# Cross-attention and expert layer: which engine lowers the scores by their maxima

## The chip, the cores and the metric

One Trainium2 chip, all eight cores, the same program on each. The metric is device microseconds of the slowest core. Per core there are TensorE (PE, its weight loads PEld), VectorE (DVE), ScalarE (ACT), GpSimd (POOL) and SyncE (SP), each with a queue of its own that is worked in order; semaphores hold an instruction until another engine has counted up.

## The reference

The layer is cross attention and then a mixture of experts. Only the attention matters here:

```python
q = rope(rms_norm(layernorm(x) @ Wq.T), ids)             # 16 heads of 128
k = rope(rms_norm(kv_in @ Wk.T), ids); v = kv_in @ Wv.T  # 4 heads; kv_in = context and x, 1536 rows
scores = einsum('bhqd,bhkd->bhqk', q, repeat(k, 4)) * SCALE
attn = softmax(scores) @ repeat(v, 4)
x = x + attn @ Wo.T
x = x + ffn(layernorm(x))        # sigmoid gate, top 2 of 8 experts, and a shared expert (sw1, sw2, sw3)
```

Each core takes 128 of the 1024 query rows and all 1536 keys of its batch.

## The kernel before

The program has three stages: keys, values and queries are projected (to about 115 us of the profile); attention (115 to 217 us); the experts (to 253 us). The change lies in the attention.

Attention runs `STEPS` = 48 steps: 4 groups `g` (one head of keys, four heads of queries, 512 columns), 12 key tiles `kt` of 128 in each, `s = 12 g + kt`. Every product of exact numbers is made of high and low halves, so a step has, on TensorE:

- `scores(s)`: three 512-column matmuls (L551 to L553) into `ps_s[s % 3]`, a ring of three PSUM banks;
- `shift(s)`: a fourth (L559), the matrix `minus` (all -1) times `diagm` (the maxima of the four heads on a diagonal), which takes the largest score of each query off every key's score. Its end counts `s_mm`;
- `values(s)`: three matmuls (L573, L574, L576) of the exponentials with the values. L573 waits for `ph_done`, L576 for `pl_done`.

ScalarE takes two exponentials of the scores, `p` (L907, full) and `ph` (L910, rounded); GpSimd makes `pl = p - ph` (L1059); VectorE adds `p` to a running sum in the PSUM bank `ps_acc` (L1259; the first addition of a group adds two tiles of `p`). TensorE's queue is a software pipeline, two steps deep: iteration `s` issues `scores(s + 2)`, `shift(s + 2)`, some maxima, `values(s)`. `scores(s + 3)` waits for `ph_done` of step `s`, since they share a bank.

Beside this, the maxima of the next group are found in pieces, 12 a group: a matmul (L531) into one of two banks `ps_m`, a reduction by VectorE (L1189). The matmul waits for the reduction of the piece but one before. `MAXIMA_IN` says how many go into each key tile's iteration: 12 in key tiles 0 to 7, and after key tile 8 VectorE's `shifts` (L1196, L350) makes the diagonal. Once a group, `sums` (L586) adds the running sums over the keys, ScalarE copies the group's output (L782, `oraw`, counted by `o_copied`; the next group's first `values` waits for it), `project_out` (L605) multiplies the four heads by Wo in iterations 3 to 6 of the next group, and VectorE adds each to `xres` (L1243, `add_head`, key tiles 4 to 7).

In spare places the shared expert's weights are split: 11 pieces `SW_AT` (eight of 128x384, three of 128x512): ScalarE copies the high half (L782), VectorE subtracts the low half (L1272). ScalarE waits for their transfers, `sw_loaded` (issued at L433, L434).

Of the kernel before, what the change touches and what calls it, by code (L numbers as in the profile page):

```python
# [14 lines left out]
H, KVH, HD = 16, 4, 128  # L15
# [34 lines left out]
for _p in PROJ:  # L50
    if _p[0] != "v":
# [22 lines left out]
SW_AT = {(1, 9): 0, (1, 10): 1, (1, 11): 8, (2, 9): 2, (2, 10): 3, (2, 11): 4,  # L74
         (3, 1): 5, (3, 2): 6, (3, 3): 7, (3, 5): 9, (3, 7): 10}
# [4 lines left out]
OUT_AT = 3  # L80

# [36 lines left out]


def build(nc, x, ctxt, pos, wk, wv, wq, wo, normw, inv_freq, ident, wexp, sw13, sw2, gate, expert_bias, before, out):  # L120
    with ExitStack() as top:
# [121 lines left out]
        W_OUT = REP * D  # L243
        experts = [part(at + e * W_EXP // 2, W_EXP // 2, BF16) for e in range(2)] + [
# [78 lines left out]
        part_sums = sem("part_sums")  # L323
# [52 lines left out]
        with nc.Block() as block:  # L376
# [67 lines left out]
            def _(pe):  # L444
# [335 lines left out]
            def _(act):  # L780
# [119 lines left out]
                for s in range(STEPS):  # L900
                    g, kt = divmod(s, KT)
                    act.wait_ge(s_mm, s + 1)
# [7 lines left out]
                    act.activation(ph[:, s % RING], ps_s[s % RING], ACT.Exp, scale=SCALE).then_inc(ph_done, 1)  # L910
                    if (g, kt) in SW_AT:
# [165 lines left out]
            def _(dve):  # L1077
# [168 lines left out]
                for s in range(STEPS):  # L1246
                    g, kt = divmod(s, KT)

                    if 1 <= kt and s < STEPS - 1:

                        dve.wait_ge(p_done, s + 1)
                        if s == 1:
                            dve.wait_ge(k_low, NU)
# [5 lines left out]
                        dve.tensor_tensor(acc[:, g % 2] if last else ps_acc, p[:, (s - 1) % RING] if kt == 1 else ps_acc,  # L1259
# [3 lines left out]
                    if g + 1 < KVH:  # L1263
                        for k in MAXIMA[kt]:
                            maxima(g + 1, k)
                        if kt == 8:
                            shifts(g + 1)
                    if (g, kt) in SW_AT:
                        n = SW_AT[g, kt]
                        plain, high, low = sw_piece(n)  # L1270
                        dve.wait_ge(sw_high_done, SW_ORDER.index(n) + 1)
                        dve.tensor_tensor(low, plain, high.bitcast(F32), ALU.subtract).then_inc(sw_low_done, 1)  # L1272
# [169 lines left out]
```

## Time and profile before

| what | us |
|---|---|
| median of the runs shown (3: 254.38 to 280.75) | 256.21 |
| the profiled execution, its own time | 254.62 |
| its span on the slowest core, core 7 | 252.8 |
| spans of the eight cores | 247.5 to 252.8 |

The span runs from a core's first instruction to its last; 1.8 us of the execution's time lie outside. TensorE's granted clock is 1.00 of full speed (2.4 GHz) throughout the attention. A matmul's row shows its length in the pipeline, 0.39 us for 512 columns; the next one starts 0.23 us after it, and that spacing is its cost. The rows of the other engines overlap their successors by some 0.1 us in the same way.

### The profile page before, as it was taken

The numbers are of one execution on the slowest core, as the hardware profiler recorded it, in microseconds if no ns is written. First come the engines' busy times: TensorE is split into PE (matmuls) and PEld (weight loads), VectorE is DVE, ScalarE is ACT, GpSimd is POOL, SyncE is SP. The second block draws the span as 40 slices with busy tenths as digits, with TensorE's granted clock in tenths as the row PEclk, the third lists the DMA queues.
The fourth block names the chain that finished last, engine by engine and source line by source line (L and its number), as shares of the span: only waits on it lengthen the run. The fifth ranks groups of instructions, "written<-read, shape, count | busy, mean of one in ns | idle before, by whom it ended". The sixth has DMA issues, their size and how long they took to land.

```text
span 252.8 us, 3901 instructions; the slowest of 8 cores (247.5 to 252.8 us)
## 1 busy us (share of the span) xinstructions
PE 237.9 (94%) x1244; PEld 189.4 (75%) x1244; DVE 179.0 (71%) x285; ACT 143.8 (57%) x403; POOL 152.9 (60%) x162
## 2 busy tenths in 40 slices
PE   7399979997998999998999999999999999999995
PEld 4277868885886888886888876787777667688884
DVE  2369798866839785688677576997698766377743
ACT  4266946478774968737556644665457756444220
POOL 1048999967988899614876654579446965222000
PEclk9779999999999999999999999999999999999999
DMA  6899516006000000005999900407999899800001
GB/s 159 170 290 288 137 41 181 29 3 249 0 1 3 0 0 0 4 0 158 194 215 219 282 15 4 166 0 120 157 153 223 173 146 155 167 0 3 0 3 41
DMA packets 8451, 26.22 MB, mean 104 GB/s; under 512 B 1392, under 2 KB 2032, under 8 KB 6768
## 3 DMA queue, kind: packets, MB, share of 16 engines
q0 software_dynamic: 1152, 9.44, 23.3%
q1 hardware_dynamic: 7280, 16.54, 21.4%
q8 instruction: 10, 0.16, 0.3%
q14 instruction: 9, 0.07, 0.1%
HBM read 35.15 MB, written 0.26 MB: 140 GB/s over the span
## 4 chain that ended last, share of the span: by engine, by line
PE 67%; POOL 11%; DVE 7%; DMA 7%; issue 3%; ACT 2%; SPq 2%; DVEq 0%; POOLq 0%; ACTq 0%
PE banks L576 4%; PE banks L463 4%; PE banks L469 4%; PE banks L472 4%; PE banks L701 4%; PE banks L531 4%; DMA kv_plain<-in_wv 4%; PE banks L552 4%; PE banks L553 4%; PE banks L551 4%; PE banks L605 4%; PE banks L574 4%; PE banks L573 4%; PE banks L559 4%; POOL work_plain L966 3%
## 5 line engine op out<-in xcount | busy, mean ns | idle before, releaser
L1059 POOL TENSOR_TENSOR work<-work_plain,work 128x512 fp32r<-128x512 f32 x48 | 63.1, 1320 | 34.0 <-ACT work L910 28.5
L907 ACT ACTIVATE work_plain<-banks 128x512 f32<-128x512 f32 x48 | 28.9, 601 | 37.0 <-PE banks L559 34.4
L1189 DVE TENSOR_REDUCE mx<-banks 128x1 f32<-128x512 f32 (+1 forms) x48 | 31.7, 685 | 17.3 <-PE banks L531 17.3
L463 PE MATMUL banks<-work 128*128 128x512 f32 x108 | 30.4, 402 | 1.1 <-ACT work L782 1.1
L469 PE MATMUL banks<-work 128*128 128x512 f32 x108 | 29.5, 392 | 0.3 <-DVE work L1132 0.3
L472 PE MATMUL banks<-work 128*128 128x512 f32 x108 | 29.2, 390 | 0.0
L910 ACT ACTIVATE work<-banks 128x512 fp32r<-128x512 f32 x48 | 28.7, 598 | 0.0
L1002 POOL TENSOR_TENSOR work_plain<-work_plain 128x512 f32<-128x512 f32 x16 | 24.2, 1514 | 3.3 <-ACT work_plain L843 1.6
L843 ACT ACTIVATE work_plain<-banks,rr 128x128 f32<-128x128 f32 x64 | 18.4, 378 | 10.5 <-POOL rr L993 9.3
L1259 DVE TENSOR_TENSOR banks<-banks,work_plain 128x512 f32<-128x512 f32 x35 | 24.0, 687 | 0.3
L469 PEld LDWEIGHTS banks<-work 128*128 128x128 f32 x108 | 20.2, 188 | 5.1 <-DVE work L1132 0.7
L551 PE MATMUL banks<-q,kv 128*128 128x512 f32 x48 | 24.0, 499 | 0.0
L463 PEld LDWEIGHTS banks<-work 128*128 128x128 f32 x108 | 20.0, 192 | 5.1 <-issue 1.5
L472 PEld LDWEIGHTS banks<-work 128*128 128x128 f32 x108 | 20.3, 188 | 4.4
L1163 DVE TENSOR_TENSOR work_plain<-work_plain 128x512 f32<-128x512 f32 x16 | 14.8, 924 | 9.4 <-PE banks L503 5.6
L831 ACT ACTIVATE work_plain<-banks 128x128 f32<-128x128 f32 x64 | 17.0, 297 | 5.7 <-PE banks L472 5.4
L576 PE MATMUL banks<-work,kv 128*128 128x512 f32 x48 | 19.3, 401 | 0.9 <-POOL work L1059 0.9
L782 ACT ACTIVATE kv<-banks 128x512 fp32r<-128x512 f32 x24 | 14.5, 620 | 9.1 <-PE banks L472 6.5
L573 PE MATMUL banks<-work,kv 128*128 128x512 f32 x48 | 19.0, 397 | 0.3 <-ACT work L910 0.3
L552 PE MATMUL banks<-q,kv 128*128 128x512 f32 x48 | 18.9, 395 | 0.0
L553 PE MATMUL banks<-q,kv 128*128 128x512 f32 x48 | 18.9, 394 | 0.0
L574 PE MATMUL banks<-work,kv 128*128 128x512 f32 x48 | 18.8, 393 | 0.0
(158 smaller groups left out, 528.5 us busy)
## 6 DMA issues: line engine op xcount, KB each, us to landing
kv<-in_wexp POOLq DMA_DIRECT2D x6, 1152.0 KB, 18.8
kv_plain<-in_wq SPq DMA_DIRECT2D x4, 1024.0 KB, 7.0
work_plain<-in_wo SPq DMA_DIRECT2D x4, 1024.0 KB, 10.4
work<-in_wexp POOLq DMA_DIRECT2D x2, 1152.0 KB, 23.7
q_plain<-in_ctxt SPq DMA_DIRECT2D x8, 256.0 KB, 3.7
work_plain<-in_sw SPq DMA_DIRECT2D x1, 1536.0 KB, 29.0
kv_plain<-in_wk SPq DMA_DIRECT2D x4, 256.0 KB, 5.8
kv_plain<-in_wv SPq DMA_DIRECT2D x4, 256.0 KB, 9.2
```

What stands on the lines that cost most here:

```text
L463: pe.matmul(ps, high[:, c], weights[:, 0, c], start=(c == 0), stop=False)
L469: pe.matmul(ps, high[:, c], weights[:, 1, c], start=False, stop=False)
L472: mm = pe.matmul(ps, low[:, c], weights[:, 0, c], start=False, stop=(c == DC - 1))
L551: pe.matmul(ps_s[s % RING], kh[:, g, keys], q[:, g, 0], start=True, stop=False)
L552: pe.matmul(ps_s[s % RING], kl[:, g, keys], q[:, g, 0], start=False, stop=False)
L553: pe.matmul(ps_s[s % RING], kh[:, g, keys], q[:, g, 1], start=False, stop=False)
L573: pe.matmul(ps_o, vh[:, g, keys], ph[:, s % RING], start=(kt == 0), stop=False)
L574: pe.matmul(ps_o, vl[:, g, keys], ph[:, s % RING], start=False, stop=False)
L576: pe.matmul(ps_o, vh[:, g, keys], pl[:, s % RING], start=False, stop=(kt == KT - 1)).then_inc(pv_mm, 1)
L907: act.activation(p[:, s % RING], ps_s[s % RING], ACT.Exp, scale=SCALE).then_inc(p_done, 1)
L1059: pool.tensor_tensor(pl[:, s % RING], p[:, s % RING], ph[:, s % RING].bitcast(F32), ALU.subtract)\
L1189: dve.tensor_reduce(mx[:, g % 2, heads[0]:heads[1], c:c + 1].rearrange("p h a -> p (h a)"), ps_m[max_bank(j)][:, 0:count * n].rearrange("p ...
```

## The change

Of the 48 steps 30 (`VEC_STEPS`) lose their shift matmul. VectorE lowers them instead: it adds a 128x512 tile that holds the negative maxima to the scores in PSUM, and ScalarE's `p` waits for `lowered` in those steps. The tile is made once a group: a fifth kind of matmul, `spread_maxima`, writes `minus` times `diagm` into the bank `ps_gr`, and ScalarE copies it to SBUF (`lowered_by`). The 36 maxima of groups 1 to 3 are laid out over steps 0 to 30 by a table by step. The low halves of the shared weights are made by GpSimd, and the pieces stand at other steps. ScalarE begins each running sum with a third exponential into `ps_acc`, so that VectorE's first addition reads one tile of `p`.

```diff
-MAXIMA_IN = (2, 2, 1, 2, 0, 1, 2, 2)
+MAXIMA_IN = (6, 0, 2, 0, 1, 1, 2, 0, 0, 0, 1, 2, 1, 2, 2, 0, 1, 2, 1, 0, 1, 0, 0, 2, 2, 2, 2, 0, 1, 1, 1, 0, 0, 0, 0, 0)
+SHIFT_AT = (8, 19, 31)
-SW_AT = {(1, 9): 0, (1, 10): 1, (1, 11): 8, (2, 9): 2, (2, 10): 3, (2, 11): 4,
-         (3, 1): 5, (3, 2): 6, (3, 3): 7, (3, 5): 9, (3, 7): 10}
+SW_AT = {(3, 3): 2, (1, 3): 9, (3, 4): 5, (3, 7): 4, (3, 5): 6, (2, 5): 3, (1, 11): 10, (2, 11): 0, (3, 11): 7, (1, 6): 1, (1, 5): 8}
+VEC_SHIFT = ((5, 6, 7, 8, 10, 11), (2, 3, 4, 5, 6, 7, 8, 9, 11), (2, 3, 4, 5, 6, 7, 8, 9, 11), (2, 5, 6, 7, 8, 9))
+MAX_SPREAD = 10
...
+        lowered_by = [oraw] + [kv_plain[:, 0, g % 2 * 512:(g % 2 + 1) * 512] for g in range(1, KVH)]
...
+                        if (s - RING) % KT == 0:
+                            pe.wait_ge(acc_begun, (s - RING) // KT + 1)
...
+                    mm = pe.matmul(ps_s[s % RING], kh[:, g, keys], q[:, g, 1], start=False, stop=s in VEC_STEPS)
+                    if s in VEC_STEPS:
+                        mm.then_inc(s_mm, 1)
...
+                def spread_maxima(g):
+                    pe.wait_ge(diagm_done, g + 1)
...
+                    pe.matmul(ps_gr, minus[:, :], diagm[:, g % 2], start=True, stop=True).then_inc(max_spread, 1)
...
+                    if s == 1:
+                        spread_maxima(0)
+                    elif kt == MAX_SPREAD and g + 1 < KVH:
+                        spread_maxima(g + 1)
...
-                    act.wait_ge(s_mm, s + 1)
+                    if s in VEC_STEPS:
+                        act.wait_ge(lowered, VEC_STEPS.index(s) + 1)
+                    else:
+                        act.wait_ge(s_mm, s + 1)
...
+                    if kt == 0:
+                        act.wait_ge(acc_done, (KT - 1) * g)
...
+                        act.activation(ps_acc, ps_s[s % RING], ACT.Exp, scale=SCALE).then_inc(acc_begun, 1)
...
+                    if s == 2 or (kt == KT - 1 and g + 1 < KVH):
+                        spread = 0 if s == 2 else g + 1
+                        act.wait_ge(max_spread, spread + 1)
...
+                        copy(lowered_by[spread], ps_gr).then_inc(max_copied, 1)
...
+                    if (g, kt) in SW_AT:
...
+                        pool.wait_ge(sw_high_done, SW_ORDER.index(n) + 1)
+                        pool.tensor_tensor(low, plain, high.bitcast(F32), ALU.subtract).then_inc(sw_low_done, 1)
...
+                    if s + 2 in VEC_STEPS:
+                        dve.wait_ge(s_mm, s + 3)
+                        dve.wait_ge(max_copied, (s + 2) // KT + 1)
+                        dve.tensor_tensor(ps_s[(s + 2) % RING], ps_s[(s + 2) % RING], lowered_by[(s + 2) // KT], ALU.add)\
+                            .then_inc(lowered, 1)
```

The queues, in the three places of which the prediction speaks. In the rows of after the line numbers are that file's: scores L563 to L565, shift L575, maxima L541 (reduction L1242), values L600, L601, L603, the running sum L1312, `add_head` L1296, the lowering L1319, GpSimd's `pl` L1107 and its new subtraction L1113.

First TensorE's queue, iteration 21 (group 1, key tile 9), before:

```order
L551 MATMUL banks<-q,kv 128x512 [waits ph_done,k_low]
L552 MATMUL banks<-q,kv 128x512
L553 MATMUL banks<-q,kv 128x512
L559 MATMUL banks<-work,minus 128x512 [waits diagm_done]
L573 MATMUL banks<-work,kv 128x512 [waits ph_done]
L574 MATMUL banks<-work,kv 128x512
L576 MATMUL banks<-work,kv 128x512 [waits pl_done]
```

The same iteration after:

```order
L563 MATMUL banks<-q,kv 128x512 [waits ph_done,k_low]
L564 MATMUL banks<-q,kv 128x512
L565 MATMUL banks<-q,kv 128x512
L600 MATMUL banks<-work,kv 128x512 [waits ph_done]
L601 MATMUL banks<-work,kv 128x512
L603 MATMUL banks<-work,kv 128x512 [waits pl_done]
```

Seven matmuls become six; the wait for the maxima's diagonal is gone from here.

VectorE's queue, iterations 17 and 18 (group 1, key tiles 5 and 6, between two projections), before:

```order
L1259 TENSOR_TENSOR banks<-banks,work_plain 128x512 [waits acc_done,p_done]
L1243 SCALAR_TENSOR_TENSOR xres<-banks,inv,xres 128x512 [waits x_added,inv_done,out_mm]
L1189 TENSOR_REDUCE mx<-banks 128x1 [waits max_mm]
L1259 TENSOR_TENSOR banks<-banks,work_plain 128x512 [waits acc_done,p_done]
L1243 SCALAR_TENSOR_TENSOR xres<-banks,inv,xres 128x512 [waits x_added,inv_done,out_mm]
L1189 TENSOR_REDUCE mx<-banks 128x1 [waits max_mm] x2
```

The same two iterations after:

```order
L1312 TENSOR_TENSOR banks<-banks,work_plain 128x512 [waits acc_done,p_done]
L1296 SCALAR_TENSOR_TENSOR xres<-banks,inv,xres 128x512 [waits x_added,inv_done,out_mm]
L1319 TENSOR_TENSOR banks<-banks,kv_plain 128x512 [waits max_copied,s_mm]
L1242 TENSOR_REDUCE mx<-banks 128x1 [waits max_mm] x2
L1312 TENSOR_TENSOR banks<-banks,work_plain 128x512 [waits acc_done,p_done]
L1296 SCALAR_TENSOR_TENSOR xres<-banks,inv,xres 128x512 [waits x_added,inv_done,out_mm]
L1319 TENSOR_TENSOR banks<-banks,kv_plain 128x512 [waits max_copied,s_mm]
L1242 TENSOR_REDUCE mx<-banks 128x1 [waits max_mm]
```

In each iteration the lowering of the step two ahead stands behind `add_head`, which waits for a projection, and ahead of the reductions.

GpSimd's queue from group 3 on, after its transfers of experts, before:

```order
L1059 TENSOR_TENSOR work<-work_plain,work 128x512 [waits pv_mm,ph_done] x10
```

and after:

```order
L1107 TENSOR_TENSOR work<-work_plain,work 128x512 [waits pv_mm,ph_done] x2
L1113 TENSOR_TENSOR work<-work_plain,q 128x384 [waits sw_high_done]
L1107 TENSOR_TENSOR work<-work_plain,work 128x512 [waits pv_mm,ph_done]
L1113 TENSOR_TENSOR work<-work_plain,q 128x384 [waits sw_high_done]
L1107 TENSOR_TENSOR work<-work_plain,work 128x512 [waits pv_mm,ph_done]
L1113 TENSOR_TENSOR work<-work_plain,q 128x384 [waits sw_high_done]
L1107 TENSOR_TENSOR work<-work_plain,work 128x512 [waits pv_mm,ph_done] x2
L1113 TENSOR_TENSOR work<-work_plain,q 128x384 [waits sw_high_done]
L1107 TENSOR_TENSOR work<-work_plain,work 128x512 [waits pv_mm,ph_done] x4
L1113 TENSOR_TENSOR work<-work_plain,q 128x384 [waits sw_high_done]
```

Five subtractions came in between the `pl` of this group; six more stand in groups 1 and 2.

## Rows read from the trace of the kernel before

**Rows 1.** The page's head: span of the slowest core.

```profile
span 252.8 us, 3901 instructions; the slowest of 8 cores (247.5 to 252.8 us)
```

**Rows 2.** Busy time by engine, the attention's four groups, 114.80 to 217.09, summed.

```profile
sum 102.29, PE 101.07 PEld 77.46 DVE 76.97 ACT 59.86 POOL 67.62; mean PE 25.27 PEld 19.37 DVE 19.24 ACT 14.97 POOL 16.90
```

**Rows 3.** Waits of TensorE there: total us, times, longest.

```profile
PE banks L576 <- POOL work L1059: 0.9, 2, 0.6
...
```

**Rows 4.** Timeline of TensorE, three iterations without maxima: start, length, line.

```profile
135.84 0.40 PE L553 MATMUL banks<-q,kv 128*128 128x512 f32 x1
136.08 0.39 PE L559 MATMUL banks<-work,minus 128*128 128x512 f32 x1
...
137.70 0.39 PE L559 MATMUL banks<-work,minus 128*128 128x512 f32 x1
...
140.02 0.39 PE L576 MATMUL banks<-work,kv 128*128 128x512 f32 x1
```

**Rows 5.** Timeline of ScalarE, the exponentials of the step lowered at 136.08.

```profile
136.51 0.60 ACT L907 ACTIVATE work_plain<-banks 128x512 f32<-128x512 f32 x1 [0.54 <-PE banks L559]
137.00 0.59 ACT L910 ACTIVATE work<-banks 128x512 fp32r<-128x512 f32 x1
```

**Rows 6.** Timeline of GpSimd, the same step.

```profile
137.67 1.29 POOL L1059 TENSOR_TENSOR work<-work_plain,work 128x512 fp32r<-128x512 f32 x1 [0.33 <-ACT work L910]
```

**Rows 7.** Timelines of VectorE and ScalarE: a group's first addition, and who waited.

```profile
142.83 1.13 DVE L1259 TENSOR_TENSOR banks<-work_plain 128x512 f32<-128x512 f32 x1
...
144.07 0.60 ACT L907 ACTIVATE work_plain<-banks 128x512 f32<-128x512 f32 x1 [1.06 <-DVE banks L1259]
```

**Rows 8.** Lines L1259 and L1272: shortest, median, longest ns; first and last start.

```profile
L1259 DVE TENSOR_TENSOR banks<-banks,work_plain x35: 668/689/700, 122.7 to 212.3; 128x512 f32<-128x512 f32 x35
...
L1272 DVE TENSOR_TENSOR work<-work_plain,q x8: 966/1103/1425, 162.9 to 199.1; 128x384 fp32r<-128x384 f32 x8
```

**Rows 9.** Timelines of TensorE and VectorE at the attention's start.

```profile
117.56 0.63 PE L531 MATMUL banks<-kv,q 128*128 128x512 f32 x2
118.52 0.47 PE L573 MATMUL banks<-work,kv 128*128 128x512 f32 x1 [0.33 <-ACT work L910]
...
119.79 0.50 PE L576 MATMUL banks<-work,kv 128*128 128x512 f32 x1 [0.56 <-POOL work L1059]
...
117.99 1.29 DVE L1189 TENSOR_REDUCE mx<-banks 128x1 f32<-128x512 f32 x2 [0.17 <-PE banks L531]
```

**Rows 10.** Timeline of VectorE, group 1, key tiles 7 and 8.

```profile
158.42 0.74 DVE L1243 SCALAR_TENSOR_TENSOR xres<-banks,inv,xres 128x512 f32<-128x512 f32 x1
...
160.76 0.69 DVE L1259 TENSOR_TENSOR banks<-banks,work_plain 128x512 f32<-128x512 f32 x1
161.36 0.15 DVE L1196 TENSOR_REDUCE mtop<-mx 128x4 f32<-128x12 f32 x1
...
162.26 0.68 DVE L1259 TENSOR_TENSOR banks<-banks,work_plain 128x512 f32<-128x512 f32 x1
```

**Rows 11.** Chain that ended last, one projection of a head (two instructions).

```profile
157.51 0.86 PE banks L605 x2
```

**Rows 12.** Timelines of TensorE and ScalarE where group 3 begins.

```profile
193.09 0.39 PE L576 MATMUL banks<-work,kv 128*128 128x512 f32 x1
...
194.25 0.42 PE L573 MATMUL banks<-work,kv 128*128 128x512 f32 x1
...
193.52 0.60 ACT L782 ACTIVATE work_plain<-banks 128x512 f32<-128x512 f32 x1 [1.23 <-PE banks L576]
```

**Rows 13.** SyncE's issue of the second transfer of shared weights, and its us to landing.

```profile
116.07 1.83 SPq L434 DMA_DIRECT2D work_plain<-in_sw  x1
...
work_plain<-in_sw SPq DMA_DIRECT2D x1, 768.0 KB, 30.4
```

**Rows 14.** GpSimd: the group of L1059 (busy, mean ns, idle before), and the line L966.

```profile
L1059 POOL TENSOR_TENSOR work<-work_plain,work 128x512 fp32r<-128x512 f32 x48 | 63.1, 1320 | 34.0 <-ACT work L910 28.5 <-PE banks L576 5.3
...
L966 POOL TENSOR_TENSOR work_plain<-work_plain x26: 454/468/997, 24.6 to 99.3; 128x128 f32<-128x128 f32 x26
```

More of the change, by code:

```diff
@@ L61 @@
 X_FREE = 8
-MAXIMA_IN = (2, 2, 1, 2, 0, 1, 2, 2)
-MAXIMA = {kt: tuple(range(sum(MAXIMA_IN[:kt]), sum(MAXIMA_IN[:kt + 1]))) for kt in range(KT)}
 STEPS = KVH * KT
+MAXIMA_IN = (6, 0, 2, 0, 1, 1, 2, 0, 0, 0, 1, 2, 1, 2, 2, 0, 1, 2, 1, 0, 1, 0, 0, 2, 2, 2, 2, 0, 1, 1, 1, 0, 0, 0, 0, 0)
+SHIFT_AT = (8, 19, 31)
+LATER_MAXIMA = [(g, k) for g in range(1, KVH) for k in range(NMAX)]
+MAXIMA = {s: LATER_MAXIMA[sum(MAXIMA_IN[:s]):sum(MAXIMA_IN[:s + 1])] for s in range(len(MAXIMA_IN))}
+assert sum(MAXIMA_IN) == len(LATER_MAXIMA)
 RING = 3
@@ L80 @@
 OUT_AT = 3
+VEC_SHIFT = ((5, 6, 7, 8, 10, 11), (2, 3, 4, 5, 6, 7, 8, 9, 11), (2, 3, 4, 5, 6, 7, 8, 9, 11), (2, 5, 6, 7, 8, 9))
+VEC_STEPS = tuple(g * KT + kt for g in range(KVH) for kt in VEC_SHIFT[g])
+MAX_SPREAD = 10
+assert min(VEC_SHIFT[0]) >= 5 and all(min(v) >= 2 for v in VEC_SHIFT)
 HALVES = tuple(slice(j * D // 2, (j + 1) * D // 2) for j in range(2))
@@ L322, in build @@
         acc_done, sums_mm, inv_done = sem("acc_done"), sem("sums_mm"), sem("inv_done")
-        part_sums = sem("part_sums")
+        part_sums, acc_begun = sem("part_sums"), sem("acc_begun")
+        max_spread, max_copied, lowered = sem("max_spread"), sem("max_copied"), sem("lowered")
         sw_high_done, sw_low_done = sem("sw_high_done"), sem("sw_low_done")
@@ L651, in _ @@
                     shift(s)
-                for k in MAXIMA[0]:
-                    maxima(1, k)
+                for of in MAXIMA[0]:
+                    maxima(*of)
                 for s in range(STEPS):
@@ L659, in _ @@
                         shift(s + 2)
-                    if g + 1 < KVH and s:
-                        for k in MAXIMA[kt]:
-                            maxima(g + 1, k)
+                    for of in MAXIMA.get(s, ()) if s else ():
+                        maxima(*of)
                     values(s)
+                    if s == 1:
+                        spread_maxima(0)
+                    elif kt == MAX_SPREAD and g + 1 < KVH:
+                        spread_maxima(g + 1)
                     if s == STEPS - 3:
@@ L1060, in _ @@
                         .then_inc(pl_done, 1)
+                    if (g, kt) in SW_AT:
+                        n = SW_AT[g, kt]
+                        plain, high, low = sw_piece(n)
+                        pool.wait_ge(sw_high_done, SW_ORDER.index(n) + 1)
+                        pool.tensor_tensor(low, plain, high.bitcast(F32), ALU.subtract).then_inc(sw_low_done, 1)
                     if g and kt == 1:
@@ L1251, in _ @@
                         dve.wait_ge(p_done, s + 1)
-                        if s == 1:
-                            dve.wait_ge(k_low, NU)
+                        if kt == 1:
+                            dve.wait_ge(acc_begun, g + 1)
                         else:
@@ L1262, in _ @@
                         add_head(g - 1, kt - OUT_AT - 1)
[L1263 to L1272, printed above, removed]
+                    if s + 2 in VEC_STEPS:
[3 more added lines that the diff above has]
+                            .then_inc(lowered, 1)
+                    for of in MAXIMA.get(s, ()):
+                        maxima(*of)
+                    if s in SHIFT_AT:
+                        shifts(SHIFT_AT.index(s) + 1)
                     if s == STEPS - 1:
```

19 lines of the change are left out of this document (16 added, 3 removed).

## The prediction

> **What bounds the kernel now.** I read the page's head first, then busy time by engine over the attention, then TensorE's waits there, then the timelines of single steps. The span is 252.8 us [rows 1]; the execution took 254.62, so 1.8 us lie outside it and nothing in the change reaches them. The attention has 102.29 us, and TensorE is busy for 101.07 of them; VectorE for 76.97, GpSimd 67.62, ScalarE 59.86 [rows 2]. TensorE's waits for another engine sum to little: 0.9 us for GpSimd is the largest entry [rows 3]. So the stage costs what TensorE's queue holds. From 135.84 to 140.02 lie 18 matmuls, the same seven lines in every step, so one 512-column matmul costs 4.18 / 18 = 0.232 us [rows 4], whatever length its row shows.
>
> The chain behind a step has slack. The shift at 136.08 lets ScalarE begin 0.43 us later; its second exponential ends at 137.59 [rows 5], GpSimd begins 0.08 later and ends at 138.96 [rows 6]; TensorE comes to the matmul that needs it, L576, only at 140.02 [rows 4]. 1.06 us are spare. The change spends that spare time.
>
> **The change part by part.**
>
> *The shifts.* 30 matmuls go, 30 x 0.232 = -6.97. Four spreading matmuls of the same form come, +0.93. Maxima, sums and projections keep their number. Net -6.04, certain as demand on TensorE; whether it is time depends on the rest.
>
> *The lowering's latency.* An addition of an SBUF tile to a PSUM tile written back to PSUM is what L1259 does: 689 ns, 668 to 700 in 35 of them [rows 8]. ScalarE started 0.11 us after such an addition's end: 142.83 + 1.13 = 143.96, then 144.07 [rows 7]. The chain from the last score matmul's start becomes 0.43 + 0.69 + 0.11 + 1.08 (two exponentials, 136.51 to 137.59) + 0.08 + 1.29 + 0.08 (GpSimd's end to TensorE, taken like ScalarE's to GpSimd) = 3.76 us. Before, the same stretch of TensorE's queue was 18 matmuls, 4.18 us; without its three shifts it is 15, 3.48. Where three lowered iterations stand bare in a row, TensorE waits 0.28 us; each maximum, shift or projection between fills 0.23 or more. By the new table hardly a stretch is that bare: steps 21 and 33 have two and one fillers, but there the lowering is queued behind `add_head` and a projection, up to 0.8 us late as I walk the queue. I charge 0.3 us at each: +0.6. Bounds: 0, if VectorE is on time, and 30 x 0.28 / 2.5 = 3.4 (15 matmuls are two and a half iterations), if every lowered step were bare.
>
> *VectorE.* Its whole load, by spacing: 43 running additions at 0.60 (160.76 to 161.36 [rows 10]) 25.8; 36 reductions at 0.60 (1.29 for two, less the overlap [rows 9]) 21.6; 12 `add_head` at 0.66 (0.74 less 0.08 [rows 10]) 7.9; three `shifts` at 0.90 (161.36 to 162.26) 2.7; 30 lowerings at 0.60, 18.0. Together 76 us, under TensorE's 95. It is not the bound on average, but is locally: iterations 16 to 19 hold four additions, four `add_head`, four lowerings (7.4), four reductions (2.4) and `shifts` (0.9), 10.7 us, where TensorE has 24 + 4 matmuls (6.5) and three projections at 0.86 [rows 11] (2.6), 9.1. The lag is worked off in iterations 20 to 23. I charge 0.3 for one late projection (`project_out` waits for the previous `add_head`); bounds 0 and 1.6 in group 1, 1.3 in group 2.
>
> *Start.* Six reductions instead of two stand ahead of the first `values`. The matmul of a piece waits for the reduction of the piece but one before, so the sixth starts after four reductions: 117.99 + 4 x 0.60 = 120.4; L576 of step 0 then starts at about 121.15, not 119.79 [rows 9]: +1.36, less 4 x 0.232 taken from later: +0.43. Bounds 0 and 1.4.
>
> *Begun sums and copies on ScalarE.* Four exponentials into PSUM and four copies, 0.5 us of spacing each (136.51 to 137.00), 4 us on an engine with 42 us idle. No row shows ScalarE writing PSUM; the same exponential to SBUF is 0.60 [rows 5], the ends are half that and twice that, and at either only the group borders feel it. There `oraw`'s copy stands behind both. Before, L573 of group 3 started 1.16 us after L576 of group 2, the copy (0.43 + 0.60) between them [rows 12]. With the shift gone and no maximum in iteration 36 TensorE arrives after 0.93. Take +0.5 for that border, 0 to 1.2; groups 1 and 2 have one or two maxima there, 0. The first addition of a group, 1.13 [rows 7], becomes 0.69, off the path. `scores` of steps 15, 27 and 39 wait for `acc_begun`, about 1.5 us early: 0.
>
> *GpSimd.* The low halves: a 128x512 subtraction costs 1.29 [rows 6]; 128x384 is not shown, between 0.47 for 128x128 and 1.29, in line 1.02 [rows 14]. Eight and three: 12.0 us on a queue that idled 34.0 [rows 14]. Where they stand close, iterations 39 to 41, GpSimd needs 1.29 + 1.02 = 2.31 a step and TensorE 6 x 0.232 + 0.86 = 2.25: just late. +0.4; bounds 0 and 3 (1.29 for each, and `pl` 0.2 longer as the mean of 1320 allows). VectorE is rid of what cost it 0.97 to 1.43 apiece [rows 8]; it was off the path.
>
> *An earlier wait for weights.* The first piece moves from iteration 21 to 15. The weights land at 116.07 + 30.4 = 146.5 [rows 13]; ScalarE comes to that copy at about 145.5 and holds the exponentials of step 16 for some 1 us, which a projection on TensorE mostly covers. +0.2, 0 to 1.5.
>
> Sum: -6.97 + 0.93 + 0.6 + 0.3 + 0.43 + 0.5 + 0.4 + 0.2 = -3.6. From 254.62: 251.0 us. The execution I start from lies between the lowest (254.38) and the median (256.21) of the runs shown.
>
> **The rivals.**
>
> A, *the spare time suffices*: every wait above is hidden except the start. -6.97 + 0.93 + 0.43 = -5.6: 249.0. For it: 1.06 us of slack in the barest stretch, and fillers nearly everywhere. Against: the chain grows by 0.80 while each dropped shift takes 0.23 off the cover.
>
> B, *VectorE's queue sets the pace in the projection steps*: the surplus of 1.6 and 1.3 us in groups 1 and 2 falls on TensorE whole, because a lowering behind `add_head` waits for a projection that itself waits for VectorE. 2.9 in place of the 0.6 counted for the two: 253.3, no change. For it: in-order queues with a wait in each direction. Against: iterations 20 to 23 are light, and two steps of lead lie between.
>
> C, *GpSimd's subtractions land on the path*, slower: they stand directly ahead of the next `pl`, which L576 awaits. If all 12.0 us came through on top of A it is 261.0. It decides where `pl` plus subtraction exceeds TensorE's step, 2.25 us at a projection and 1.39 at a bare step. For it: five of eleven pieces stand within nine steps of group 3. Against: 34 us of idle time, and single pieces spread over groups 1 and 2.
>
> D, *the lowering is held up by GpSimd*. L1272, with two tiles in SBUF, took 966 to 1425 ns beside GpSimd, longer than a wider L1259 with one tile in PSUM, 689 [rows 8]. If the lowering behaved like the former, 0.42 us longer (1.10 less 0.69), about half of 30 x 0.42 would come through: 251.0 + 6 = 257. For it: GpSimd is busier than before. Against: L1259 never took over 700 with GpSimd at work in two thirds of the stage. The Trainium skill (Perfetto Trace Analysis, "Optimizing Scalar/DVE Operations") warns that VectorE and GpSimd share an SBUF read port, so that moving work from the one to the other might not help; its page "SBUF — State Buffer" ("Who interferes with whom") limits that to VectorE instructions with two SBUF inputs. By that limit D does not happen, and the trace agrees in L1259's 668 to 700.
>
> **How the numbers follow.** Forecast 0.45, A 0.22, B 0.21, C 0.07, D 0.05. The forecast spans 249.8 to 252.2. A measurement tells about 2% from no change, here 249.5 and 259.7. Faster by over 2%: four fifths of A and a little of the forecast, 0.21. Slower: C and a fifth of D, 0.08. The rest 0.71. A spans 248.4 to 249.6. For the range, 248.7 to 255.5 leaves out a quarter of A, C, D and a little of B, about 0.2.
>
> **What would show it.** Right: shift matmuls 18 in place of 48; TensorE's busy time in the attention 5 to 7 us down, its waits up from 1 to some 3 us, found before L576 (for GpSimd) and before L573 of groups 1 to 3; lowerings of 0.69 us; L576 of step 0 about 1.3 us later; the attention some 98.7 us long. Wrong: TensorE idle over 5 us, or under 1; lowerings over 0.75; waits of L573 for ScalarE in most lowered steps; a change of more than 1 us outside the attention, where nothing is edited.

## The result, and the profile after

The changed kernel takes 252.26 us (median of 4 runs), the kernel before 255.29 beside it: a ratio of 0.9878, 95% interval 0.9839 to 0.9916. One of the four executions of the kernel before took 280.75 us, in a slower state that such programs fall into now and then (two of the ten of no_lower below took 283 and 284); it is in the median, which is 254.38 without it, and not in the ratio. Measured twice more beside the experiments the ratio was 0.9867 (0.9828 to 0.9906) and 0.9885 (0.9851 to 0.9919). So it is about 1.2% faster, which is within 2%; forecast were 251.0 us and no change of over 2%.

The profiled execution took 252.35 us. The head of its page:

```profile
span 250.3 us, 3924 instructions; the slowest of 8 cores (246.7 to 250.3 us)
```

2.5 us less than [rows 1]. The attention, from its first score matmul (116.19) to the first matmul of the last group's sums (214.57), cut in four stretches (length, busy us of each engine, granted clock, DMA share, GB/s):

```profile
116.19:141.00 24.81, 23.64 (x100) 18.12 (x99) 22.41 (x37) 16.32 (x31) 15.99 (x14) 1.00 0.92 213
141.00:166.00 25.00, 25.00 (x105) 18.51 (x104) 23.03 (x40) 16.26 (x31) 19.29 (x16) 1.00 0.32 105
166.00:191.00 25.00, 25.00 (x105) 18.64 (x104) 22.51 (x38) 15.22 (x31) 19.55 (x19) 1.00 0.73 118
191.00:214.57 23.57, 23.10 (x99) 16.78 (x98) 13.68 (x22) 15.66 (x32) 21.80 (x21) 1.00 1.02 184
sum 98.38, PE 96.74 PEld 72.06 DVE 81.63 ACT 63.46 POOL 76.63; mean PE 24.18 PEld 18.01 DVE 20.41 ACT 15.86 POOL 19.16
```

Against [rows 2] the stage is 3.91 us shorter, VectorE has 4.7 us more, GpSimd 9.0. In the second and third stretch VectorE (the third figure) is busy for 23.03 and 22.51 of 25 us, beside a TensorE that by its rows is never idle. The new instructions, and the shifts that are left, by line (shortest, median, longest ns; first and last start):

```profile
L1319 DVE TENSOR_TENSOR banks<-banks,kv_plain x24: 684/690/700, 143.2 to 208.5; 128x512 f32<-128x512 f32 x24
...
L1113 POOL TENSOR_TENSOR work<-work_plain,q x8: 994/1002/1035, 155.7 to 214.1; 128x384 fp32r<-128x384 f32 x8
L1113 POOL TENSOR_TENSOR work<-work_plain,work x3: 1295/1300/1301, 148.1 to 166.2; 128x512 fp32r<-128x512 f32 x3
...
L951 ACT ACTIVATE banks<-banks x4: 607/620/621, 119.7 to 191.9; 128x512 f32<-128x512 f32 x4
...
L586 PE MATMUL banks<-work,minus x4: 393/394/398, 124.8 to 190.0; 128*128 128x512 f32 x4
...
L575 PE MATMUL banks<-work,minus x18: 388/393/398, 118.3 to 211.3; 128*128 128x512 f32 x18
```

The 24 lowerings of groups 1 to 3 (L1319) are as long as the addition of [rows 8], and so are the six of group 0, 683 to 699 ns; 18 shifts (L575) are left of 48. The waits of the stage (us in all, times, longest):

```profile
ACT work_plain L942 <- DVE banks L1319: 27.3, 27, 2.0
...
PEld banks L603 <- POOL work L1107: 2.5, 7, 0.6
...
PE banks L541 <- DVE mx L1242: 0.9, 2, 0.6
...
ACT work L814 <- DMA work_plain<-in_sw: 0.4, 1, 0.4
PE banks L600 <- ACT work_plain L814: 0.3, 1, 0.3
```

ScalarE now waits 27.3 us for lowerings, and hardly any of it reaches TensorE.

Where the time came from is seen best in the starts of the first score matmul of each step (L551 before, L563 after), counted from step 0's. After minus before, us:

| step | 2 | 3 | 6 | 9 | 12 | 16 | 18 | 22 | 30 | 34 | 36 | 39 | 41 | 44 | 47 |
|---|---|---|---|---|---|---|---|---|---|---|---|---|---|---|---|
| difference | 0.01 | 1.65 | 1.06 | 0.64 | -0.29 | 0.02 | -0.66 | -1.71 | -1.69 | -3.09 | -3.10 | -2.54 | -2.76 | -3.45 | -3.91 |

1.65 us are lost in the first iterations and won back by step 12; 0.56 go again between steps 36 and 39. Part of the swings is maxima that stand elsewhere.

Of the 3.91 us the profiled execution keeps 2.27: the stage begins at 116.19 in place of 114.80, 1.39 later, the tail is 35.7 us in both, and 0.2 us more lie outside the span. The stage ahead is not edited; its end scatters, 109.5 to 114.8 on the eight cores before (mean 113.2), 112.6 to 116.2 after (114.2), and in the twelve profiles that follow the mean over the cores lies between 112.2 and 113.8.

### The profile page after: what moved, and what is told of

Read it like the earlier page. It is cut to its first block, busy times and chain, and to the rows that moved or that the text cites. A ratio compares the mean times of both kernels' runs of the same rounds, so it can differ in the third digit from the quotient of the medians.

```text
span 250.3 us, 3924 instructions; the slowest of 8 cores (246.7 to 250.3 us)
## 1 busy us (share of the span) xinstructions
PE 233.7 (93%) x1218; PEld 184.9 (74%) x1218; DVE 184.5 (74%) x304; ACT 147.0 (59%) x411; POOL 162.7 (65%) x173
## 4 chain that ended last, share of the span: by engine, by line
PE 69%; POOL 11%; DMA 6%; DVE 6%; issue 3%; ACT 3%; SPq 1%; DVEq 0%; POOLq 0%; ACTq 0%
PE banks L473 5%; PE banks L479 5%; PE banks L482 5%; PE banks L541 5%; PE banks L733 4%; PE banks L603 4%; PE banks L634 4%; PE banks L565 4%; PE banks L564 4%; PE banks L563 4%; PE banks L600 4%; PE banks L601 4%; DMA work_plain<-in_x 3%; DMA kv_plain<-in_wk 3%; POOL work_plain L1014 3%
## 5 line engine op out<-in xcount | busy, mean ns | idle before, releaser
L1107 POOL TENSOR_TENSOR work<-work_plain,work 128x512 fp32r<-128x512 f32 x48 | 61.5, 1291 | 21.5 <-ACT work L945 20.3
L942 ACT ACTIVATE work_plain<-banks 128x512 f32<-128x512 f32 x48 | 28.9, 602 | 29.5 <-DVE banks L1319 27.3
L1242 DVE TENSOR_REDUCE mx<-banks 128x1 f32<-128x512 f32 (+1 forms) x48 | 31.7, 682 | 8.5 <-PE banks L541 8.4
L945 ACT ACTIVATE work<-banks 128x512 fp32r<-128x512 f32 x48 | 28.9, 603 | 0.0
L1312 DVE TENSOR_TENSOR banks<-banks,work_plain 128x512 f32<-128x512 f32 x39 | 26.9, 689 | 0.8 <-ACT work_plain L942 0.3
L563 PE MATMUL banks<-q,kv 128*128 128x512 f32 x48 | 23.9, 498 | 0.0
L1216 DVE TENSOR_TENSOR work_plain<-work_plain 128x512 f32<-128x512 f32 x16 | 15.8, 990 | 9.6 <-PE banks L513 5.8
L1319 DVE TENSOR_TENSOR banks<-banks,kv_plain 128x512 f32<-128x512 f32 x24 | 16.6, 692 | 5.7 <-PE banks L565 5.6
L541 PE MATMUL banks<-kv,q 128*128 128x512 f32 (+1 forms) x52 | 18.0, 393 | 2.3 <-DVE mx L1242 2.0
L603 PE MATMUL banks<-work,kv 128*128 128x512 f32 x48 | 19.5, 406 | 0.1
L600 PE MATMUL banks<-work,kv 128*128 128x512 f32 x48 | 19.1, 397 | 0.3 <-ACT work_plain L814 0.3
L565 PE MATMUL banks<-q,kv 128*128 128x512 f32 x48 | 18.9, 394 | 0.0
```

What stands on the lines that cost most here:

```text
L541: mm = pe.matmul(ps_m[max_bank(j)][:, at:at + n], q[:, g, 0, h * P:(h + 1) * P], kh[:, g, first * P:last * P], start=True, stop=True)
L565: mm = pe.matmul(ps_s[s % RING], kh[:, g, keys], q[:, g, 1], start=False, stop=s in VEC_STEPS)
L600: pe.matmul(ps_o, vh[:, g, keys], ph[:, s % RING], start=(kt == 0), stop=False)
L603: pe.matmul(ps_o, vh[:, g, keys], pl[:, s % RING], start=False, stop=(kt == KT - 1)).then_inc(pv_mm, 1)
L942: act.activation(p[:, s % RING], ps_s[s % RING], ACT.Exp, scale=SCALE).then_inc(p_done, 1)
L1242: dve.tensor_reduce(mx[:, g % 2, heads[0]:heads[1], c:c + 1].rearrange("p h a -> p (h a)"), ps_m[max_bank(j)][:, 0:count * n].rearrange("p ...
```

## The experiments

"Attention" is the same stretch in each core's timeline. A ratio is against the kernel before on the same chip. Before: 102.3 us on every core. Changed: 98.3 to 98.4 on seven, 99.9 on core 0.

| kernel | median us (runs) | ratio, 95% interval | attention, us |
|---|---|---|---|
| again | 251.86 (6) | 0.9867 (0.9828 to 0.9906) | 98.3 to 98.4; 99.9, 99.9, 100.0 |
| again2 | 251.67 (6) | 0.9885 (0.9851 to 0.9919) | 98.3 to 98.4; 99.9 on two |
| no_lower | 258.25 (10) | 1.0115 (1.0079 to 1.0151) | 104.0; 105.6 |
| twice | 269.48 (4) | 1.0584 (1.0520 to 1.0649) | 115.7 to 115.8; 116.5, 116.6 |
| lows_vec | 255.81 (10) | 1.0025 (0.9992 to 1.0057) | 101.8 to 102.0; 102.7, 103.4 |
| max_old | 253.45 (10) | 0.9955 (0.9927 to 0.9984) | 100.7 to 100.8 |
| sums_undone | 252.26 (5) | 0.9878 (0.9832 to 0.9924) | 99.2; 100.7 to 100.8 on three |
| start2 | 251.75 (4) | 0.9874 (0.9832 to 0.9916) | 97.9 to 98.0 |
| best1 | 253.80 (10) | 0.9957 (0.9932 to 0.9982) | 101.2 |
| late_only | 253.43 (1) | | 100.8 to 100.9; 102.4 on two |
| best3 | 250.48 (6) | 0.9845 (0.9805 to 0.9886) | 98.0 to 98.2 |
| best4 | 251.43 (6) | 0.9848 (0.9802 to 0.9894) | 98.0 to 98.4 |

**The changed kernel again, twice.** No edit.

> The changed kernel once more, as the measure for the runs beside it. The attention (first score matmul to the last sums) took 98.4 us against 102.3, 3.9 less, while the time fell by 3.0. Theory 1: the missing 0.9 us is scatter of the projection stage, which the change does not touch; then over five rounds the gain is 3.5 to 4 us, ratio 0.984 to 0.987. Theory 2: something outside the attention became slower; then the gain stays at 3 us or less, and the attention begins about 1 us later on most cores than in the kernel before.

> The changed kernel once more, beside the two variants on the same chip: attention 98.3 to 98.5 on most cores, 99.9 on those whose clock drops at the start; 251.5 to 252.5 us.

The stage repeats to 0.1 us, but for single cores 1.6 us longer, other cores each time (last section). By the medians the gain was 3.2 and 2.9 us, again less than the stage's 3.9 and under the first theory's 3.5. The second theory does not fit either: the mean beginning of the stage is 113.8 and 113.4, before 113.2, and the tail is 35.7 us as before. In both profiles the slowest core is one with the longer stage; the slowest without it ended 0.7 us earlier. That is part of what is missing, but not all: start2, where no core has it, gained 3.3 us of time with a stage 4.3 shorter. The rest stays open.

**No lowering by VectorE** (no_lower).

```diff
-VEC_SHIFT = ((5, 6, 7, 8, 10, 11), (2, 3, 4, 5, 6, 7, 8, 9, 11), (2, 3, 4, 5, 6, 7, 8, 9, 11), (2, 5, 6, 7, 8, 9))
+VEC_SHIFT = ((), (), (), ())
```

> All 48 steps have their shift matmul again; the spreading matmuls, the copies, the maxima's places, the begun sums and GpSimd's subtractions stay. Theory: 30 matmuls of 0.232 us come back, 7.0 us, less about 1 us of waits before L603 that they cover: attention 104 to 105 us, so slower than the kernel before. Rival: the other edits (subtractions off VectorE, begun sums) carry part of the gain; attention 101 us or less.

104.0, as the theory had it: the 30 shifts bring 5.7 us, not 6.97, so the changed kernel loses 1.3 us of them again to waits that are not there with the shifts. The rest of the change (spreading matmuls, start) alone costs 104.0 - 102.3 = 1.7. With 48 shifts VectorE is far from full on core 0, 65.65 of 104.10 us:

```profile
sum 104.10, PE 102.67 PEld 78.38 DVE 65.65 ACT 63.81 POOL 77.26; mean PE 25.67 PEld 19.60 DVE 16.41 ACT 15.95 POOL 19.31
```

**Each lowering in two halves** (twice): two additions of half the maxima.

```diff
-copy(lowered_by[spread], ps_gr).then_inc(max_copied, 1)
+act.activation(lowered_by[spread], ps_gr, ACT.Copy, scale=0.5).then_inc(max_copied, 1)
...
+dve.tensor_tensor(ps_s[(s + 2) % RING], ps_s[(s + 2) % RING], lowered_by[(s + 2) // KT], ALU.add)\
+    .then_inc(lowered_half, 1)
+dve.wait_ge(lowered_half, n_low + 1)
```

> Each lowering is done in two additions of half the maxima: 30 more instructions of 0.6 to 0.7 us on VectorE and in the chain of every lowered step. Theory: the chain was within 0.3 us of the cover, so nearly all of it shows where steps are bare and half elsewhere: 8 to 14 us more, attention 106 to 112 us. Rival (spare time is left): under 3 us more.

More than expected: 17.4 us for 30 additions, 0.58 each, whose spacing is 0.60. But they do not cost the same everywhere. From the first score matmul of a group to that of the next, groups 0 to 3 grew by 2.7, 6.7, 5.8 and 2.1 us with 6, 9, 9 and 6 additions: 0.70 each in groups 1 and 2, 0.41 in the others. Two stretches of groups 1 and 2 on core 2 show why (columns as above):

```profile
143.00:172.00 29.00, 25.24 (x97) 16.27 (x96) 27.90 (x47) 14.01 (x28) 18.17 (x15) 1.00 0.14 55
172.00:201.00 29.00, 25.51 (x98) 16.49 (x96) 27.39 (x46) 15.00 (x29) 17.77 (x16) 1.00 0.72 112
```

VectorE is busy for 96 and 94% and TensorE idles: there the bound has changed engines. The changed kernel, at 92 and 90%, stands just short of that. In group 3 VectorE is busy for 68% only; there the cost must come from elsewhere, probably from the step's chain, which is 0.60 us longer too. No run shows that by itself.

**Low halves back to VectorE** (lows_vec), at the same steps, behind `shifts`.

```diff
-pool.wait_ge(sw_high_done, SW_ORDER.index(n) + 1)
-pool.tensor_tensor(low, plain, high.bitcast(F32), ALU.subtract).then_inc(sw_low_done, 1)
...
+dve.wait_ge(sw_high_done, SW_ORDER.index(n) + 1)
+dve.tensor_tensor(low, plain, high.bitcast(F32), ALU.subtract).then_inc(sw_low_done, 1)
```

> The 11 subtractions of low halves go back to VectorE, at the same steps. Theory: GpSimd's subtractions cost nothing that shows (its waits at steps 37 and 38 come from its transfers); on VectorE three of them fall into the projection steps of group 1 and five into group 3, at 1.0 to 1.4 us apiece, and TensorE waits 1 to 3 us more: attention 99.5 to 101.5 us. Rival: GpSimd's subtractions delay pl; attention 0.3 us or more shorter than 98.4.

3.5 us more, above the theory's range, and the whole gain in time is gone. Timeline of VectorE, TensorE and ScalarE on core 0, a projection in group 1; L1324 is one of the subtractions:

```profile
153.94 0.68 DVE L1324 TENSOR_TENSOR work<-work_plain,work 128x512 fp32r<-128x512 f32 x1
...
154.94 0.40 PE L603 MATMUL banks<-work,kv 128*128 128x512 f32 x1
155.14 0.74 DVE L1291 SCALAR_TENSOR_TENSOR xres<-banks,inv,xres 128x512 f32<-128x512 f32 x1
155.80 0.69 DVE L1314 TENSOR_TENSOR banks<-banks,kv_plain 128x512 f32<-128x512 f32 x1
156.03 1.10 PE L634 MATMUL banks<-work_plain 128*128 128x512 f32 x2 [0.69 <-DVE xres L1291]
...
156.52 0.60 ACT L942 ACTIVATE work_plain<-banks 128x512 f32<-128x512 f32 x1 [2.57 <-DVE banks L1314]
```

`add_head` comes late, the projection waits 0.69 us for it, and the lowering behind it holds ScalarE for 2.57. That is rival B, in a kernel with eleven more subtractions on VectorE.

**The maxima where they stood before** (max_old), `SHIFT_AT` with them.

```diff
+MAXIMA_IN = (2, 2, 1, 2, 0, 1, 2, 2, 0, 0, 0, 0) * 3
+SHIFT_AT = (8, 20, 32)
```

> The maxima stand where they stood before the change: two, two, one, two, none, one, two, two in key tiles 0 to 7 of each group, the shifts after key tile 8. Theory: the start is as short as before (minus 0.35), but five reductions stand in the projection steps of groups 1 and 2 beside the lowerings, VectorE's surplus there grows, and TensorE waits 0.5 to 2 us more: attention 98.5 to 100.5 us. Rival: VectorE's lead covers it; attention 98.0 or less, and the spreading of maxima was for nothing.

2.4 us more. The start is better (two reductions ahead of the first `values`), but TensorE waits 0.33 and 0.32 us for `add_head` at projections, and 0.59 and 0.60 us for GpSimd in the last key tile of groups 1 and 2. These last two do not come from key tiles 0 to 7, where reductions, `add_head` and lowerings stand together, but from `shifts`, now after key tile 8. Core 3, group 1 (GpSimd, VectorE, ScalarE, TensorE):

```profile
157.99 3.00 POOL L1107 TENSOR_TENSOR work<-work_plain,work 128x512 fp32r<-128x512 f32 x2 [1.76 <-ACT work L945]
158.69 1.15 DVE L360 TENSOR_TENSOR work<-idt,mtop 128x512 fp32r<-128x512 f32 x1
...
161.08 0.60 ACT L942 ACTIVATE work_plain<-banks 128x512 f32<-128x512 f32 x1 [2.15 <-DVE banks L1319]
...
163.60 0.50 PE L603 MATMUL banks<-work,kv 128*128 128x512 f32 x1 [0.43 <-POOL work L1107]
```

The diagonal (L360) takes 1.15 us, where in the changed kernel, at step 19, it takes 0.69; the second `pl` beside it takes 1.75 in place of 1.29. The lowering of step 23 stands behind the diagonal, ScalarE waits 2.15 us for it, and so that step's `pl` and L603 are late. The edit thus undoes two things at once, the spreading of the reductions and the place of the diagonal; no run tells them apart.

**ScalarE's begun sums undone** (sums_undone): the first addition reads two tiles of `p` again.

```diff
-act.activation(ps_acc, ps_s[s % RING], ACT.Exp, scale=SCALE).then_inc(acc_begun, 1)
...
+dve.tensor_tensor(acc[:, g % 2] if last else ps_acc, p[:, (s - 1) % RING] if kt == 1 else ps_acc,
```

> VectorE's first addition of a group reads two tiles of p again, ScalarE's third exponential goes. Attention of the changed kernel: 98.3 us. Theory: the copy of the group's output no longer stands behind that exponential, so the wait of 0.5 us at the border to group 3 shrinks by about 0.35; the first additions grow by 0.35 to 0.45 us each, off the path except in group 1; attention 97.9 to 98.4 us. Rival: VectorE has no room there and the lowering of the third step is late; attention 98.8 or longer.

0.8 us more on the five cores without the drop of the clock, so the rival's number was right: the four first additions take 0.86, 1.60, 1.00 and 0.69 us on core 4, 1.4 us more than four of 0.69, and somewhat over half of that shows. The wait at the border to group 3 shrinks from 0.52 to 0.16, and new ones of 0.36, 0.21 and 0.15 come at a maximum and at projections.

**Two maxima in place of six at the start** (start2).

```diff
-MAXIMA_IN = (6, 0, 2, 0, 1, 1, 2, 0, 0, 0, 1, 2, 1, 2, 2, 0, 1, 2, 1, 0, 1, 0, 0, 2, 2, 2, 2, 0, 1, 1, 1, 0, 0, 0, 0, 0)
+MAXIMA_IN = (2, 2, 2, 1, 1, 1, 2, 1, 0, 0, 1, 2, 1, 2, 2, 0, 1, 2, 1, 0, 1, 0, 0, 2, 2, 2, 2, 0, 1, 1, 1, 0, 0, 0, 0, 0)
```

> Two maxima instead of six ahead of the first values, four moved to steps 1 to 7. Theory: the six reductions pace TensorE at the start (gaps of 0.81, 0.88 and 0.45 us there); with two the gaps fall back to about 1.3 us as before the change, the attention takes 97.6 to 97.9 us, and the half-speed clock that one core showed just after that start is gone. Rival: the moved maxima cost as much later, because VectorE's lowerings wait behind them; attention 98.4 or longer.

98.0: 0.4 us won in the stage, just above the theory's range; in time start2 is not told apart from the changed kernel (0.9874 against 0.9867). TensorE's gaps at the start fall from 2.14 to 1.34 us; 0.29 to 0.37 come back at a maximum near step 6. No core shows the 1.6 us of the clock.

**Three edits at once** (best1): maxima 2, 2, 2, 1, 1, 1, 1, 2, `oraw`'s copy ahead of the begun sum in each group, GpSimd's expert transfers at key tile 9. **The transfers alone** (late_only).

```diff
-if g and kt == 1:
+if g and kt == 9:
     pool.wait_ge(pv_mm, KT * g)
     for e in range(E):
```

> Three waits of TensorE taken out at once: two maxima at the start (four moved to steps 1 to 7), the copy of the group's output ahead of the begun sums, and GpSimd's issue of the experts' transfers at key tile 9 instead of 1. Theory: start minus 0.35, border of group 3 minus 0.35, steps 37 and 38 minus 0.7: attention 96.7 to 97.2 us, time 1 to 1.5 us under the changed kernel. Rival: the transfers landed later hold up the experts (tail after the attention longer than 35.7 us), or the copy first delays the running sum; no gain.

> GpSimd issues its three transfers of experts at key tile 9 of each group instead of key tile 1; nothing else differs from the changed kernel. Theory (the issue holds GpSimd's queue for 1.6 us, and at key tile 9 the next step is bare on TensorE, so it waits for pl): attention 100.7 to 101.5 us instead of 98.3 (99.9 on a core with the drop of the clock), with TensorE waits of about 1 us before the third values matmul of steps 34 and 46. Rival (the former kernel's loss came from its copy ahead of the begun sums): 98.3 to 98.8.

best1 missed by 4 us, and late_only puts 2.5 of them on the transfers, as its theory had it; some 0.7 more (with the start's 0.35 won) were not taken apart. The tail stayed at 35.7 us. TensorE and GpSimd in late_only, step 34, core 3:

```profile
188.01 0.40 PE L601 MATMUL banks<-work,kv 128*128 128x512 f32 x1
189.41 0.51 PE L603 MATMUL banks<-work,kv 128*128 128x512 f32 x1 [1.00 <-POOL work L1107]
...
186.42 1.64 POOL L1066 DMA_DIRECT2D kv<-in_wexp  x3
188.08 2.52 POOL L1107 TENSOR_TENSOR work<-work_plain,work 128x512 fp32r<-128x512 f32 x2
```

Issuing three transfers keeps GpSimd from `pl` for 1.64 us, which bare steps don't cover: by the spacing of starts TensorE loses 1.17 us here and 1.02 and 0.44 in steps 46 and 47. At key tile 1 the eight matmuls of `sums` (0.80 us) cover part of it.

**The start and one border** (best3): maxima as in best1, the copy first at the border to group 3 alone. **Two more lowered steps** (best4): 39 and 40 as well.

```diff
+if g == 3 and kt == 0:
...
+    act.wait_ge(pv_mm, KT * done)
...
+    copy(oraw[:, :], ps_o).then_inc(o_copied, 1)
 if kt == 0:
     act.wait_ge(acc_done, (KT - 1) * g)
```

> Maxima at the start laid out 2, 2, 2, 1, 1, 1, 1, 2; the output's copy stands ahead of the begun sum at the border to group 3 alone; the transfers stay at key tile 1. Theory (the waits at the start and at that border are each shortened by what the two kernels before showed, and nothing follows): attention 97.1 to 97.6 us on all cores, no drop of the clock, 251.0 to 251.8 us in all. Rival (the copy ahead of the begun sum delays p and moves the wait to the next step): 97.9 to 98.4.

> As the kernel with the maxima spread at the start and the copy first at the border to group 3, and VectorE lowers two steps more, 39 and 40 (32 of 48). If their chain is covered by the projections: 0.46 us less than that kernel, 96.7 to 97.1. If VectorE or the chain is late there: no gain, or up to 0.6 us more, 97.3 to 98.2.

Neither is shorter than start2: the rivals of both were right. The border in best3, core 3, timelines of ScalarE, GpSimd and TensorE:

```profile
187.02 0.61 ACT L945 ACTIVATE work<-banks 128x512 fp32r<-128x512 f32 x1
...
187.70 1.29 POOL L1113 TENSOR_TENSOR work<-work_plain,work 128x512 fp32r<-128x512 f32 x1 [0.22 <-PE banks L603]
...
188.31 0.51 PE L600 MATMUL banks<-work,kv 128*128 128x512 f32 x1
...
189.04 0.51 PE L603 MATMUL banks<-work,kv 128*128 128x512 f32 x1
```

The wait ahead of L600 shrank from 0.51 to 0.15 us, but this step's `pl` can't start before the second exponential (L945) ends at 187.63, and runs to 188.99; L603 of the same step waits for it. (The row names an L603 as what `pl` waited for. By the program it waits at this place for the `values` of three steps before, long done.) In the next step L603 waits 0.40 us, where start2 has 0.16, because ScalarE's copy and begun sum still stand ahead of that step's exponentials. The wait moved on. In best4 these waits in the two steps after the border are 0.63 and 0.51 us, where best3 has 0.40 and 0.28: 0.46 more, which is what the two shifts gave. Against the changed kernel on the same chip (0.9885) the intervals of best3 and best4 overlap, so by time no version here is told apart from it; by the stage they are some 0.3 us shorter.

## Why the prediction was right

The time lay in the range, and the change is within 2%, as forecast. The stage's length, 98.7 forecast, came to 98.38. The profiled run lies 1.35 above 251.0, about the 1.39 by which the stage began later on its slowest core; that no term could hold, as nobody edited the code ahead of the stage. The prediction had named a change of over 1 us outside the attention as a sign against it: there was one. The later profiles, whose mean beginnings (112.2 to 113.8) lie on both sides of the 113.2 of before, speak for scatter.

Term by term, TensorE's gaps measured as the distance of two starts less 0.232 us a matmul:

- *Shifts and spreading, -6.04*: as counted.
- *The lowering's latency, +0.6 at steps 21 and 33*: the place was right, the size 0.26 and 0.21. At step 21 (VectorE, GpSimd, TensorE):

```profile
159.23 0.74 DVE L1296 SCALAR_TENSOR_TENSOR xres<-banks,inv,xres 128x512 f32<-128x512 f32 x1
159.89 0.69 DVE L1319 TENSOR_TENSOR banks<-banks,kv_plain 128x512 f32<-128x512 f32 x1
...
161.78 2.55 POOL L1107 TENSOR_TENSOR work<-work_plain,work 128x512 fp32r<-128x512 f32 x2 [1.16 <-ACT work L945]
...
162.75 0.40 PE L601 MATMUL banks<-work,kv 128*128 128x512 f32 x1
...
163.13 0.50 PE L603 MATMUL banks<-work,kv 128*128 128x512 f32 x1
```

The lowering stands behind `add_head`, the first `pl` of the two ends half way, at 163.05, and L603 starts 0.15 late. The 1.06 us of slack were nearly all used and hardly overdrawn.
- *A late projection, +0.3*: 0.12, at one projection of group 1, which starts at 157.66, 0.15 us after the `add_head` that it waits for has ended. No gap shows at the others.
- *Start, +0.43*: mis-sized, +0.80. The timeline:

```profile
118.96 0.63 PE L541 MATMUL banks<-kv,q 128*128 128x512 f32 x2
...
119.39 3.98 DVE L1242 TENSOR_REDUCE mx<-banks 128x1 f32<-128x512 f32 x6 [0.17 <-PE banks L541]
...
120.23 1.06 PE L541 MATMUL banks<-kv,q 128*128 128x512 f32 x2 [0.64 <-DVE mx L1242]
...
121.57 1.07 PE L541 MATMUL banks<-kv,q 128*128 128x512 f32 x2 [0.28 <-DVE mx L1242]
...
122.48 0.39 PE L600 MATMUL banks<-work,kv 128*128 128x512 f32 x1
...
122.94 0.39 PE L603 MATMUL banks<-work,kv 128*128 128x512 f32 x1
```

The six reductions take 3.98 us, 0.66 each, not the 0.60 read from two in a row [rows 9]: the third and the fifth wait for their matmuls, which themselves start only 0.15 us after the reduction that they wait for, so from pair to pair it is 1.35 us and not 1.20. The whole ladder of waits is 0.81 + 0.88 + 0.45 = 2.14 us where before had 1.34. L603 of step 0 starts 6.75 us after the stage's first matmul, against 4.99: 1.76 later, not 1.36.
- *Border to group 3, +0.5*: +0.63, for the reason given:

```profile
191.85 0.62 ACT L951 ACTIVATE banks<-banks 128x512 f32<-128x512 f32 x1
...
192.28 0.40 PE L565 MATMUL banks<-q,kv 128*128 128x512 f32 x1
...
192.37 0.61 ACT L814 ACTIVATE work_plain<-banks 128x512 f32<-128x512 f32 x1
...
193.03 0.50 PE L600 MATMUL banks<-work,kv 128*128 128x512 f32 x1 [0.35 <-ACT work_plain L814]
```

The copy follows the begun sum, and L600 starts 0.75 us after L565 in place of 0.23. The border to group 2 cost nothing, as forecast. A step later, in iteration 25, 0.23 us went for another reason that no term held: the second of two maxima waits there for a reduction.
- *GpSimd's subtractions, +0.4*: none in iterations 39 to 41; the two waits for `pl` behind the border even shrank, 0.87 to 0.68. Durations were as bounded, 1.00 and 1.30.
- *The earlier wait for weights, +0.2*: ScalarE waited 0.4 us, TensorE not.

Together 0.47 + 0.12 + 0.80 + 0.63 + 0.23 - 0.19 = 2.06 against 2.43 forecast; -6.04 + 2.06 = -4.0, and the stage shows -3.9; the 0.1 left is gaps too small to place. The mechanism and the largest term were right. That the waits sum to within 0.4 us of the forecast is luck in part: four of the six terms (the projection, the start, GpSimd, the weights) are off by more than half of their size, on both sides.

Two signs did not come out. TensorE's waits were to be found ahead of the third `values` matmul and at the group borders; the largest stand at the start, ahead of the matmuls of maxima (L541). And TensorE's busy time was to fall by 5 to 7 us and fell by 4.33. Its rows are 0.39 us long and the spacing 0.232, so a row hides the first 0.16 us of any gap. By rows idle time rose from 1.22 to 1.64 us, by spacing from 2.2 to 4.2.

Of the rivals, A is half true: the spare time was enough at most steps, but not at the border. B did not happen, and the experiments show what keeps it away: undoing the layout of the maxima, the move of the subtractions or the begun sums costs 2.4, 3.5 and 0.8 us, each by waits for VectorE or for the chain behind it. C fell: 12 us more on GpSimd cost TensorE nothing that its gaps show. D fell: lowerings of 683 to 700 ns with GpSimd busy for 78% of the stage.

A delay of the kind that D feared did happen in the kernel before, to other instructions. Of its 48 `pl` in the stage four on every core took 1.51 to 1.74 us in place of 1.3, each beside a VectorE instruction that reads two tiles in SBUF: the first addition of a group, or a subtraction of low halves (L1272). In the changed kernel none of GpSimd's 59 subtractions in the stage takes over 1.32 us on any core; in max_old two a core take 1.74 to 1.76 again. So the side edits do two things: they take time off VectorE's queue, and they remove or move such pairs. No run separates the two.

The Trainium skill (Perfetto Trace Analysis, "Optimizing Scalar/DVE Operations") says that moving work between VectorE and GpSimd might not help; here the eleven subtractions, which take two SBUF tiles, were worth 3.5 us of stage on GpSimd.

## What to carry to other kernels

When work moves off the bounding engine into the slack of others, count the receiving engine's queue stretch by stretch, not over the stage: here 3.9 of 6.97 us were left with other edits that cleared VectorE's queue at the same time, and any one of three undone took a fifth to nine tenths of the 3.9 us back. Doubling the moved instruction is a cheap test of what is left, if it too is read stretch by stretch: here an addition of 0.60 us cost 0.70 in groups 1 and 2, where nothing was left, and 0.41 in the others. A wait that is shortened by reordering one engine may only move to the next semaphore: look at what that instruction would have waited for next before spending an edit on it.

## What the runs showed of the hardware

TensorE's clock. Two cores 0 over the same stretches, in the changed kernel and in start2 (the granted clock is the third figure from the right):

```profile
117.00:120.00 3.00, 1.94 (x5) 1.10 (x6) 2.89 (x5) 2.53 (x6) 2.64 (x3) 0.93 1.04 320
120.00:123.00 3.00, 3.00 (x9) 2.32 (x8) 2.06 (x4) 0.00 (x0) 1.14 (x1) 0.50 1.06 184
```

```profile
117.00:120.00 3.00, 2.44 (x11) 1.65 (x11) 1.50 (x3) 2.06 (x5) 2.80 (x3) 1.00 1.15 275
120.00:123.00 3.00, 3.00 (x15) 2.44 (x14) 2.58 (x5) 2.14 (x5) 1.17 (x2) 1.00 0.92 171
```

In the former the clock falls to 0.50 of full speed (1.2 of 2.4 GHz) behind the gaps of the start and stays there for about 3 us: 9 matmuls in place of 15, and a stage of 99.9 us in place of 98.3. Starts 0.43 us apart show it on core 7 of the repeat (again):

```profile
121.33 0.63 PE L563 MATMUL banks<-q,kv 128*128 128x512 f32 x1
121.76 0.63 PE L564 MATMUL banks<-q,kv 128*128 128x512 f32 x1
```

In the eight profiles with six maxima at the start 13 of 64 cores had it there; with two, 0 of 48 (the kernel before among them). In twice no core had it at the start, but two had it 19 us into the stage, behind waits of 0.56 and 1.4 us, and their stage is 0.8 longer. What separates the 13 from the other 51, whose gaps are the same, stays open. So the start's waits cost 0.8 us more than before in themselves, and 1.6 more on a core where the clock falls.

VectorE and GpSimd. A VectorE instruction with one tile in PSUM kept its length beside GpSimd (the lowerings, 683 to 700 ns); beside one with two tiles in SBUF a `pl` took 1.51 to 1.75 us in place of 1.3, and the diagonal of `shifts` 1.15 in place of 0.69.

Three transfers issued by GpSimd in a row hold its queue for 1.64 us, more than a `pl`.
